# A graph attention kernel: the first chunk of target blocks made ten wide, and half of the features kept in DRAM

**Profiler page.** How to read it: one execution, slowest core, us unless ns; L and a number is a source line. 1 busy time by engine, 2 the same in 40 slices (tenths; PEclk the granted TensorE clock), 3 DMA queues, 4 the chain that set the end, 5 groups by cost and what they waited for, 6 DMA issues and landing times.

```text
span 1440.1 us, 59054 instructions
## 1 busy us (share of the span) xinstructions
PE 1366.5 (95%) x27532; PEld 1359.8 (94%) x27532; DVE 1365.4 (95%) x1700; ACT 1367.4 (95%) x1239; POOL 132.0 (9%) x136
## 2 busy tenths in 40 slices
PE   5777999999999999999999999999999999999996
PEld 5776989999999999999989999999999999999896
DVE  5999989989999999999999989999999999899996
ACT  3799999999999999999999999999999999899994
POOL 1100110100001100101000001000002000002000
PEclk9899999999999999999999999999999999999999
DMA  8993999538889358899267889277887175694200
GB/s 185 177 194 134 151 134 147 85 111 101 74 104 135 88 112 97 69 128 123 76 141 67 80 118 135 72 135 69 104 116 106 67 132 53 86 135 92 80 3 16
DMA packets 91069, 152.50 MB, mean 106 GB/s; under 512 B 3772, under 2 KB 78152, under 8 KB 90824
## 3 DMA queue, kind: packets, MB, share of 16 engines
q0 software_dynamic: 59136, 67.12, 52.7%
q1 hardware_dynamic: 31688, 81.61, 16.2%
HBM read 332.73 MB, written 17.31 MB: 243 GB/s over the span
## 4 chain that ended last, share of the span: by engine, by line
PE 61%; ACT 34%; DVE 2%; issue 2%; DMA 1%; SPq 0%; POOLq 0%; DVEq 0%; POOL 0%; ACTq 0%
PE psum L841 38%; ACT masks_raw L444 33%; PE psum L845 14%; PE psum L850 8%; ACT vals L430 1%; DVE masks_raw L514 1%; DVE masks_raw L639 0%; DMA drow<-first_dst_scores_dram 0%; PE psum L810 0%; DMA vals<-in_xT_dram 0%; DVE stage L661 0%; ACT stage L452 0%; DVE flat L597 0%; DVE bn L692 0%; DVE vals L609 0%
## 5 line engine op out<-in xcount | busy, mean ns | idle before, releaser
L841 PE MATMUL psum<-vals,masks_raw 128*128 128x132 f16 (+1 forms) x16384 | 1345.0, 214 | 49.2 <-DVE masks_raw L639 29.4
L444 ACT ACTIVATE masks_raw<-drow,s_steep 128x1280 fp8e4<-128x1280 f32 (+2 forms) x1139 | 1327.7, 1262 | 11.1 <-PE psum L850 8.8
L841 PEld LDWEIGHTS psum<-vals,masks_raw 128*128 128x128 fp8e4 x16384 | 1191.8, 97 | 52.3 <-issue 31.7
L845 PE MATMUL psum<-vals,adj 128*128 128x132 f16 x5376 | 957.4, 221 | 1.2 <-issue 1.2
L639 DVE TENSOR_TENSOR masks_raw<-masks_raw,adj 128x2560 uint16<-128x2560 uint16 (+2 forms) x448 | 612.7, 1368 | 13.7 <-issue 13.2
L514 DVE TENSOR_SCALAR masks_raw<-drow,s_neg 128x1280 fp8e4<-128x1280 f32 (+2 forms) x653 | 523.5, 828 | 18.1 <-PE psum L850 13.9
L845 PEld LDWEIGHTS psum<-vals,adj 128*128 128x128 fp8e4 x5376 | 516.8, 96 | 3.1 <-issue 3.1
L850 PE MATMUL psum<-vals,flat 128*128 128x66 f16 x3712 | 236.0, 192 | 0.4 <-issue 0.4
L850 PEld LDWEIGHTS psum<-vals,flat 128*128 128x128 fp8e4 x3712 | 226.5, 96 | 0.5 <-issue 0.5
L389 POOL DMA_DIRECT2D adj<-in_adj_dram x112 | 92.4, 828 | 1175.4 <-PE psum L850 910.9
L850 PE MATMUL psum<-vals,adj 128*128 128x66 f16 x1920 | 180.3, 192 | 1.0 <-issue 1.0
(11 more groups left out here) (60 smaller groups left out, 150.0 us busy)
## 6 DMA issues: line engine op xcount, KB each, us to landing
adj<-in_adj_dram POOLq DMA_DIRECT2D x80, 640.0 KB, 11.0
vals<-vals_dram SPq DMA_DIRECT2D x48, 792.0 KB, 5.0
drow<-dst_scores_dram SPq DMA_DIRECT2D x10, 1280.0 KB, 10.4
vals_dram<-vals SPq DMA_DIRECT2D x16, 792.0 KB, 6.1
adj<-in_adj_dram POOLq DMA_DIRECT2D x16, 512.0 KB, 8.2
adj<-in_adj_dram POOLq DMA_DIRECT2D x16, 384.0 KB, 24.4
vals<-in_xT_dram SPq DMA_DIRECT2D x8, 512.0 KB, 6.8
x_res<-in_x_dram SPq DMA_DIRECT2D x5, 640.0 KB, 10.2
```

The source lines that it names most:

```text
L444: last = nc.scalar.activation(masks[:, i % RING, h, t, 0:width(k)], d[:, h], ACT.Sigmoid, scale=STEEP, bias=s_steep[:, n, hh:hh + 1], satu ...
L841: nc.tensor.matmul(psum[:, bank, o:o + w], masks[:, i % RING, h, t, js], vals[:, n, h, 0:w], start=n == 0 and o == 0, stop=False, skip_gro ...
L845: return nc.tensor.matmul(o, adj8[:, n, js], vals[:, n, :, VA:VT], start=False, stop=n == NT - 1, skip_group_check=True)
```

**Timings so far.**

- median of the runs: 1441.66 us
- the profiled execution's own time: 1441.86 us
- its span: 1440.1 us
- TensorE matmul busy: 1366.5 us (95%)
- VectorE busy: 1365.4 us (94.8%)
- ScalarE busy: 1367.4 us (95%)
- GpSimd busy: 132.0 us
- DMA queue of the adjacency: 67.12 MB, 52.7% of 16 engines' span
- mean DMA rate: 106 GB/s

**Reference program.**

```python
h_prime = (x @ weight.T).reshape(n, heads, f_out)
alpha_src = jnp.sum(h_prime * att_src, axis=-1)
alpha_dst = jnp.sum(h_prime * att_dst, axis=-1)
C = alpha_src[None, :, :] + alpha_dst[:, None, :]
adj_t = adj_matrix.T[..., None]
tau = adj_t * jnp.exp(jnp.maximum(0.2 * C, C))
tau_sum = jnp.sum(tau, axis=1, keepdims=True)
att_weights = tau / tau_sum
z = jnp.einsum('mnh,nhf->mhf', adj_t * att_weights, h_prime)
out = layernorm(x + z.reshape(n, heads * f_out) + bias)
```

**Patch.** The chunks are 10, 10, 9, 9, 9, 9 and 8 blocks. A ten-block chunk leaves no free columns in the adjacency buffer: the first two heads' features go to the end of the values' buffer, the others' are gathered in the last rows of the adjacency buffer, stored to DRAM and read back in pieces of eight tiles into the residual's buffer. The second half's values are made 18 groups behind instead of 14, so that four of their eight parts fall into the second pass. Four groups are compared early instead of six, some compares change engine, three groups of the second pass are split, the features' scale is put into the weights ahead of the projection, and the first row of scores is stored and loaded by ScalarE's queue.

```diff
-    FIRST = 6
-    BLOCKS = [FIRST] + [MB] * ((NT - FIRST) // MB)
-    BLOCKS.append(NT - sum(BLOCKS))
+    BLOCKS = [10, 10, 9, 9, 9, 9, 8]
+    FIRST = BLOCKS[0]
...
-    EARLY = RING
+    EARLY = 4
+    LAG = 18
...
-                   [(a // G + 14, 1, a, a + 8) for a in range(0, NT, 8)])
+                   [(a // G + LAG, 1, a, a + 8) for a in range(0, NT, 8)])
...
+    feat_dram = nc.dram_tensor("other_heads_features_dram", (P, NT * HP * FO), F32, kind="Internal").ap()
...
-        return k >= 2 and g % 4 == 1
+        return g % 4 == 1 and (k >= 2 or k == 1 and g > LAG)
...
         if k == 0:
-            return 2 if g < EARLY else 1
+            return 2 if g < EARLY or g % 4 == 2 else 1
         if g % 2 or g == 4:
-            return 2 if k % 2 and g == 21 or k == 1 and g % 8 == 5 else 1
+            return 2 if k % 2 and g == 21 else 1
...
+        feat_first = vals_raw[:, NT * (HP * VT // 2 - HP * FO):].rearrange("p (t f) -> p t f", t=NT)
...
-        feat = adj_raw[:, :, FIRST * P // 4:FIRST * P // 4 + F]
+        KEPT = NT - -(-NT * HP * FO * 4 // MC)
+        feat_out = adj_raw[:].rearrange("p t m -> p (t m)")[:, KEPT * MC // 4:KEPT * MC // 4 + NT * HP * FO]
...
+        feat_in = x_res[:].rearrange("p j f -> p (j f)")[:, 0:2 * 8 * HP * FO].rearrange(
+            "p (b t f) -> p b t f", b=2, t=8)
...
# SyncE's queue
-            load_xt(range(1, NXB - 2))
-            sp.wait_ge(first_ready, 1)
-            sp.dma_start(first_scores, d_tr_first[0:HP * FIRST]).then_inc(first_stored, 16)
-            load_xt(range(NXB - 2, NXB))
-            sp.wait_ge(first_stored, 16)
-            sp.dma_start(drow_raw[:, 0, 0:HP * FIRST * P], ...
+            load_xt(range(1, NXB))
...
-            load_x(0)
+            sp.wait_ge(feat_copied, NXB)
+            sp.dma_start(feat_dram, feat_out).then_inc(feat_stored, 16)
+            sp.wait_ge(feat_stored, 16)
+
+            def load_features(q):
+
+                if q >= 2:
+                    sp.wait_ge(products_ready, 2 * part_of(1, 8 * (q - 2)) + 2)
+                sp.dma_start(feat_in[:, q % 2],
+                             feat_dram[:, 8 * q * HP * FO:8 * (q + 1) * HP * FO].rearrange(
+                                 "p (t f) -> p t f", t=8)).then_inc(feat_loaded[q % 2], 16)
+
+            load_features(0)
+            load_features(1)
             for r in range(2, NP):
...
+                if s == 1 and a + 16 < NT:
+                    load_features(a // 8 + 2)
+                if s == 1 and b == NT - 16:
+                    sp.wait_ge(products_ready, 2 * NP)
+                    load_x(0)
...
# GpSimd's queue
+                if (u + 1) * UNIT * G > KEPT:
+
+                    pool.wait_ge(feat_stored, 16)
                 load_adj(0, u)
...
-                    if c == 1:
-
-                        pool.wait_ge(products_ready, 2 * part_of(1, u * UNIT * G) + 2)
...
# ScalarE
+            act.wait_ge(first_ready, 1)
+            act.dma_start(first_scores, d_tr_first[0:HP * FIRST]).then_inc(first_stored, 16)
+            act.wait_ge(first_stored, 16)
+            act.dma_start(drow_raw[:, 0, 0:HP * FIRST * P], ...
...
# VectorE, for each batch of eight tiles projected
-                for t in range(2):
-                    dst = feat[:, b * XB:(b + 1) * XB].rearrange("p (a t) f -> p a t f", t=2)[:, :, t]
-                    last = nc.vector.scalar_tensor_tensor(
-                        out=dst, in0=src[:, :, t, 0:F], scalar=HI_SCALE * LO,
-                        in1=bias_b[:].unsqueeze(1).to_broadcast([P, XB // 2, F]), op0=ALU.mult, op1=ALU.add)
+                for i, dst in enumerate((feat_first, feat_out_t)):
+                    fs = slice(i * HP * FO, (i + 1) * HP * FO)
+                    last = nc.vector.tensor_tensor(
+                        dst[:, b * XB:(b + 1) * XB].rearrange("p (a t) f -> p a t f", t=2), src[:, :, :, fs],
+                        bias_b[:, fs].unsqueeze(1).unsqueeze(1).to_broadcast([P, XB // 2, 2, HP * FO]), ALU.add)
...
+                src = feat_first[:, a:b]
+                if s:
+                    src = feat_in[:, a // 8 % 2]
+                    dve.wait_ge(feat_loaded[a // 8 % 2], 16 * (a // 16 + 1))
```

More of the change, by code:

```diff
@@ L39, in gat_kernel @@
     BANKS = 8
-    assert H == 2 * HP and BLOCKS[-1] == BANKS
+    assert H == 2 * HP and sum(BLOCKS) == NT and max(BLOCKS) == MB and BLOCKS[-1] == BANKS
     W = FO + 1
@@ L162, in gat_kernel @@
         stage = stage_raw[:].rearrange("p (j h s w) -> p j h s w", h=HP, s=2, w=W)
+        feat_out_t = feat_out.rearrange("p (t f) -> p t f", t=NT)
         x_res = sb("x_res", [P, MB, F], F32)
+        feat_in = x_res[:].rearrange("p j f -> p (j f)")[:, 0:2 * 8 * HP * FO].rearrange(
+            "p (b t f) -> p b t f", b=2, t=8)
         s_neg = sb("s_neg", [P, NT, H], F32)
@@ L216, in gat_kernel @@
         bias_scaled = sem("bias_scaled")
+        w_scaled = sem("w_scaled")
+        feat_stored = sem("feat_stored")
+        feat_loaded = [sem(f"feat_loaded{i}") for i in range(2)]
         att_proj = sem("att_proj")
@@ L322, in _ @@
                 bias_loaded, 16)
-            load_xt(range(1, NXB - 2))
-            sp.wait_ge(first_ready, 1)
-            sp.dma_start(first_scores, d_tr_first[0:HP * FIRST]).then_inc(first_stored, 16)
-            load_xt(range(NXB - 2, NXB))
-            sp.wait_ge(first_stored, 16)
-            sp.dma_start(drow_raw[:, 0, 0:HP * FIRST * P],
-                         first_scores.rearrange("(a j) m -> a (j m)", a=1).to_broadcast(
-                             [P, HP * FIRST * P])).then_inc(drow_loaded[0], 16)
+            load_xt(range(1, NXB))
             sp.wait_ge(d_tr_ready, 1)
@@ L457, in copy_lows @@
                 last.then_inc(lows_out, 1)
+            act.wait_ge(first_ready, 1)
+            act.dma_start(first_scores, d_tr_first[0:HP * FIRST]).then_inc(first_stored, 16)
+            act.wait_ge(first_stored, 16)
+            act.dma_start(drow_raw[:, 0, 0:HP * FIRST * P],
+                          first_scores.rearrange("(a j) m -> a (j m)", a=1).to_broadcast(
+                              [P, HP * FIRST * P])).then_inc(drow_loaded[0], 16)
             act.wait_ge(first_thresholds, 1)
@@ L507, in _ @@
             dve.wait_ge(params_loaded, 32)
+            nc.vector.tensor_scalar(w_ext[:, 0:F], w_ext[:, 0:F], HI_SCALE * LO, None, ALU.mult).then_inc(
+                w_scaled, 1)
             dve.wait_ge(att_proj, 1)
@@ L535, in _ @@
                     "p a (t f) -> p a t f", t=2)
-                if b == 0:
-                    nc.vector.tensor_copy(d_first.rearrange("p h (a t) -> p a t h", t=2),
-                                          src[:, 0:FIRST // 2, :, F + H:F + H + HP]).then_inc(d_first_copied, 1)
                 nc.vector.tensor_copy(s_col[:, b * XB:(b + 1) * XB].rearrange("p (a t) h -> p a t h", t=2),
@@ L543, in _ @@
                                       src[:, :, :, F + H:F + 2 * H]).then_inc(scores_copied, 1)
+                if b == 1:
+                    dve.wait_ge(scores_copied, 2)
+                    nc.vector.tensor_copy(d_first, d_col[:, 0:HP, 0:FIRST]).then_inc(d_first_copied, 1)
                 if b == 0:
                     dve.wait_ge(bias_scaled, 1)
-                for t in range(2):
-                    dst = feat[:, b * XB:(b + 1) * XB].rearrange("p (a t) f -> p a t f", t=2)[:, :, t]
-                    last = nc.vector.scalar_tensor_tensor(
-                        out=dst, in0=src[:, :, t, 0:F], scalar=HI_SCALE * LO,
-                        in1=bias_b[:].unsqueeze(1).to_broadcast([P, XB // 2, F]), op0=ALU.mult, op1=ALU.add)
+                for i, dst in enumerate((feat_first, feat_out_t)):
[3 more added lines that the diff above has]
+                        bias_b[:, fs].unsqueeze(1).unsqueeze(1).to_broadcast([P, XB // 2, 2, HP * FO]), ALU.add)
                 last.then_inc(feat_copied, 1)
@@ L555, in _ @@
                         first_ready, 1)
-                    dve.wait_ge(scores_copied, 2)
                     firsts = slice(0, EARLY * G)
@@ L598, in products @@
                         prods[:, r % 2, i, 0:n, 0:FO].rearrange("p (t h) w -> p t h w", h=HP),
-                        feat[:, a:b, s * HP * FO:(s + 1) * HP * FO].rearrange("p t (h w) -> p t h w", h=HP),
+                        src.rearrange("p t (h w) -> p t h w", h=HP),
                         pq_exp[:, i, a:b, hs].unsqueeze(3).to_broadcast([P, b - a, HP, FO]),
@@ L792, in _ @@
                              start=True, stop=True).then_inc(att_proj, 1)
+            pe.wait_ge(w_scaled, 1)
             pe.wait_ge(w_ext_ready, 1)
@@ L799, in _ @@
                     pe.wait_ge(feat_copied, 1)
-                    pe.wait_ge(scores_copied, 1)
                     nc.tensor.matmul(psum[0:HP * FIRST, 0, 0:P], d_first.rearrange("p h t -> p (h t)"), ident,
```

**After the run.** New time over old: 1.0199, so slower.

The kernel with the change takes 1470.11 us (median of 4 runs, 1469.57 to 1470.99) against 1441.48 us before on the same chip: a ratio of 1.0199, 95% interval 1.0184 to 1.0214, 28.6 us slower. The profiled span is 1467.7 us.

The account below looks back on a forecast made before the run. ScalarE and VectorE were taken as full, with spare time only in TensorE's six-block first pass. First chunk's end at 278 us, 1135 us for 54 blocks and a 14 us tail gave 1427; four nine-block chunks made 1431. Predicted 1430 us, 1419 to 1442.

Parts of the forecast that it names:

- Storing and reading back the features: Features' trip through DRAM: 4 MB beside an otherwise masked stream, taken as free.
- room in the second pass: Second pass: VectorE has room for half of the second values, since five splits are missing there.
- The first row of scores: Start: the row grows from 768 to 1,280 KB, competes with loads of xT; start estimated 6 us later.
- The end of the first chunk: First chunk, both passes: ScalarE compares 204 instead of 139 us, end from 207.2 to near 272, with later start 278.
- The 54 other blocks: After the first chunk: 54 blocks instead of 58, at 21.0 us each, 1135 us.
- 1 us for each nine-block chunk: Four nine-block chunks: compares' fixed part costs 3.7 us more of ScalarE, idle share takes about 3; 1 us each.
- The tail: End of the kernel, after the last chunk: 14 us.
- The rival that I priced at 1452 us: First pass starved by 10 us, nine-block chunks pay 3.7 us each: about 1452 us; slower overall got 0.11.
- The gain of 11 us: Whole kernel: 1430 us predicted through filling TensorE's spare first-pass time; faster by over 0.2% with 0.76.

**Why the prediction was wrong.**

The main cause of the 28.6 us is the order of two transfers in SyncE's queue. Half of the heads' features now come back from DRAM in pieces, and the load of piece q+2 stands behind the store of the values of part q. VectorE makes these values; for the last three pieces it asks for piece q+2 immediately after part q and then stands still for a store and a load, and TensorE and ScalarE run out of masks and free slots behind it. VectorE waits six times for features, 36.6 us in sum: the last three waits (6.3, 6.1 and 11.7 us) are these, and the first three (0.9, 2.1 and 9.6 us) come where the loads stand in a backlog of stores that took 7.6 to 12.7 us each. With each load issued ahead of the store, and nothing else changed, the kernel took 1.0039 times the time before in place of 1.0199; with the chunk widths of before put back and the order kept it took 1.0196. So about 23 of 28.6 us are the order, and no part of the loss that these runs can tell comes from the wider chunk.

Point by point:

- Storing and reading back the features was taken as free, because it is 4 MB beside a masked stream. This is the step that failed. With only the first two of the eight pieces loaded, and read again by the later products, the kernel took 0.9986 times the time before: by the ratios the six later loads cost 31 us, 23 of them by their order. I counted bytes, not what the queue waits for ahead of each load and when the reader wants it. A piece of 256 KB took 2.6 us to land at 188.8 us; the reader waited 6.1 us for it.
- VectorE was said to have room in the second pass for four parts of the values. In the kernel with the change it had, around the seam of the passes: from 150 to 222 us it was busy 40.31 us of 72. With no waits for features left it was busy 49.34 us of 50 from 172 to 222 us, so the room was not large. But busy time was not what it lacked first. The values of the last parts follow each other with no part of the first heads between them, so the products of a piece come directly behind the part whose store stands ahead of its load. The three waits of this kind, 6.3, 6.1 and 11.7 us, end at 172, 192 and 218 us, around the seam of the two passes. The last was the longest: at 206.6 us the adjacency of the next chunk began to load, and the same 256 KB took 8.2 us.
- The first row of scores was to start the compares 6 us later. Its load took 6.70 us for 1,280 KB where 768 KB took 5.76, and ScalarE's wait for it grew from 21.5 to 24.6 us: 3 us, half of the estimate.
- The end of the first chunk was forecast at 278 us; it was 315.6. Of the 37.6 us, moving the loads ahead gave back 21.9 (293.7), letting ScalarE issue them 4.4 more (289.2), and leaving six of them out 4.0 more (285.2). The last 7 us, and the 3 us by which the start was earlier than forecast, are a second error: I summed ScalarE's compares alone. With ScalarE issuing the loads, ScalarE was busy 45.23 us of 50 from 172 to 222 us, where VectorE was the fullest, and 60.12 us of 67 from 222 to 289 us, where TensorE was busy 65.85. In this pass only three groups are split, so TensorE has the wide products in 29 of 32 groups. That the other two engines set its length is read from these windows; no run changed the number of split groups.
- The 54 other blocks were forecast at 1135 us and 1 us for each nine-block chunk, 1139 us; they took 1453.96 - 315.58 = 1138.4 us. A nine-block chunk took 190.5 us, 21.2 per block, a ten-block one 209.9 us, 21.0 per block. The tail was 13.7 us, forecast 14. These terms held.
- The rival that I priced at 1452 us had the first pass starved by the wider adjacency rows and the features together. VectorE waited 3.7 us for adjacency between 25 and 300 us; the slowdown came by waits that I hadn't named.
- The gain of 11 us that the wider first chunk was to bring isn't there: with the loads ahead of the stores, wide and narrow first chunk measured 1447.4 and 1448.4 us, ratios 1.0039 and 1.0041. The narrow one had longer waits for transfers (13.5 us for features and 5.2 us for the residual against 8.8 us), so a few us either way stay open; with two loads only the wide one was 2 us under the kernel before.

The Trainium skill (Perfetto Trace Analysis, Tensor Engine Instruction) says that ScalarE and VectorE take their instructions strictly first in, first out. The trace agrees: VectorE stood 9.6 us before the products at 157.5 us; the masks that TensorE lacked, for 8.3 us until 160.3, were made by VectorE only right behind these products, and ScalarE stood 7.0 us for the same products. The Trainium skill also says (DMA: Bandwidth & Descriptors, Issuing engines are not separate DMA queues) that starting transfers from several engines saves only the time of issuing them. More was saved here: issuing took 0.32 us a load, but with the loads taken from SyncE's queue to ScalarE's the 8.8 us of waits that were left with the loads ahead of the stores went to zero, because the queue's own waits for earlier stores no longer stood ahead of them. For the bandwidth itself the rule isn't contradicted: the six transfers still cost about 4.6 us, by the ratios of the kernel in which ScalarE issues them (1.0018) and of the one with two loads only (0.9986).

**What to carry to other kernels.**

When a buffer moves to DRAM, write down for each load what stands ahead of it in its queue, and check that none of that needs the work of the engine that waits for the load; a load that is issued only after the store of what its reader made just before is no prefetch. Issue loads before the waits of stores, or from an engine that has already met the load's own condition. And when a stage is widened to fill an idle engine, sum every engine over both passes, since the engine that was idle in one may set the length of the other.

**What the runs showed of the hardware.**

- The time of a transfer differed by a factor of two to four with the stream beside it: the store of 792 KB of values landed in 3.3 us at 185 and at 206 us, and in 7.6 to 12.7 us between 61 and 152 us, where the first chunk's adjacency was still loading; 256 KB of features took 2.6 us at 189 us, and 8.2 us at 210 us, where the next chunk's adjacency had begun to load.
- TensorE's mean granted clock was 0.83 from 150 to 222 us, a mixture of its two levels of 1.2 and 2.4 GHz, in the stretch where it had stood idle for 8.3 us until 160 us and for 9.0 us until 197 us; with ScalarE issuing the loads it was 0.98 and 0.93 in the stretches from 100 to 172 and from 172 to 222 us. TensorE's busy time over the whole kernel was 1382.1 us, against 1374.8 us for the same products with two loads only, where its clock was 0.98 from 150 to 222 us. What the lower clock itself cost of the kernel's time was not separated from the waits.
- Six loads that no engine waited for by name, 1.5 MB in a kernel that loads 67 MB of adjacency, still cost about 0.3% of its time (ratios 1.0018 and 0.9986).
